# A graph-attention edge loop rewritten for pairs of tiles, with all gathered rows added by TensorE

## The chip, the core and the metric

The kernel runs on one core of a Trainium2 chip. The core has five engines, each with its own in-order instruction queue: TensorE (PE, with its weight loads shown as PEld), VectorE (DVE), ScalarE (ACT), GpSimd (POOL) and SyncE (SP). They meet only through semaphores. The metric is the device time of one execution in microseconds (us); less is better.

## What is computed

x has 12500 nodes of 256 features; 200000 edges are sorted by target `dst` and have 16 attributes each. The first part is a graph attention (GATv2, 4 heads of 64) on the layer-normed x, with self loops whose attributes are the mean of the node's incoming ones. The second is a mixture of four experts whose gate is another, small graph attention (131072 edges).

```python
s = x_l[src] + x_r[dst] + e_feat                 # e_feat = e_attr @ W_e.T
s = jax.nn.leaky_relu(s, NEG_SLOPE)              # 0.2
alpha = jnp.einsum('ehc,hc->eh', s, att)
amax = jax.ops.segment_max(alpha, dst, num_segments=n)
ex = jnp.exp(alpha - amax[dst])
denom = jax.ops.segment_sum(ex, dst, num_segments=n)
alpha = ex / (denom[dst] + 1e-16)
out = jax.ops.segment_sum(alpha[..., None] * x_l[src], dst, num_segments=n)
```

## The kernel before

A first stage sorts the edges into blocks of 128 target nodes (98 blocks), in **tiles** of 128 edges that belong to one block each, and computes the tables `xl_table` (x_l) and `xr_table` (x_r) in HBM. How many tiles a block needs depends on the data; the number of **groups** of four tiles is fixed at the most that can occur, 415 for the first graph, so the last groups hold only filler edges. With the reference's own draw 1613 of the 1660 tiles hold edges, and the last 47 are filler, whose indices all name one row of zeros.

The **edge loop** of the first graph (`sync_`, `pool_`, `tensor_`, `scalar_` and `vector_edges_loop` with `G1`) takes one group per step; `UNROLL` = 8 steps stand in the body of a hardware loop. In a step for group t:

- SP loads the records of the group (indices, slot in the block, attributes) and, for each of the four tiles, the 128 rows of x_r of its block (`trow`). POOL gathers the rows of x_l with four indirect DMAs (L801) into one of `SLOTS` = 4 buffers. It waits for `agg_psum`, that is for PE to have aggregated group t-4. The loop on POOL also holds the scatters of the second graph's records (L597, four per group in the first 256 groups).
- DVE makes a one-hot matrix of each tile's targets (L989). PE transposes it (`transposes`, L821); ACT copies the transposes out of PSUM (L928), turns them into a penalty of -1e30 where an edge is not a node's (`pen`, L929), and copies the transposed records (`attrT`, L931).
- PE adds x_r, the attributes' product and the gathered rows in PSUM (`sums`, L839, L842, L844: two halves of two tiles). ACT (`relus`, L938) and DVE (L1002) apply the leaky relu, DVE multiplies by `att` (L1020), reduces to 16 scores (L1030) and splits them into two bf16 parts (L1033, L1038).
- PE spreads the scores over the block's nodes and adds the penalty (`masked`: L855 and eight L860 per tile), DVE takes the maxima (L1053), updates the running maxima of the block and its falls (L1083 to L1088). PE reads the new maxima back to the edges (`edge_max`, L871); DVE subtracts them (`shift`, L994), ACT exponentiates (L943) and weighs the gathered rows (L951, 16 per group).
- PE sums the weighed rows into the block's nodes (`aggregate`, L880, L884), and DVE adds them to the block's accumulator `acc1` with the rescaled old sums (L1069, L1071).

PE's order for a step is masked(t), transposes(t+2), aggregate(t-1) tiles 0 and 1, sums(t+2) half 0, aggregate(t-1) tiles 2 and 3, sums(t+2) half 1, edge_max(t). A **register load** on DVE at the start of each step (L771) reads which blocks the tiles belong to.

After it come the **closing loop** (49 pairs of blocks: self loops, division, silu; `vector_finish`), the second graph's edge loop with the same functions (281 groups), and the experts.

## Time and profile before

| what | us |
|---|---|
| median of 3 runs | 13619.56 (13602.78 to 13624.29) |
| the profiled execution | 13638.96 |
| its span, first to last instruction | 13637.0 |
| sorting, node tables (until the edge loop's first groups) | 0 to 2753 |
| edge loop of the first graph | 2753 to 8290 |
| closing loop | 8290 to 9060 |
| edge loop of the second graph | 9060 to 12030 |
| experts | 12110 to 13637 |

All stages stand one behind the other, so the span is their sum. A share of busy time over the whole span mixes stages with different limits; the windows of one stage and the timeline of one group say more. In a timeline, the bracket behind an instruction is the time for which its engine had been idle and what ended that.

### The profile page before, as it was taken

The page shows a single profiled execution, that of the slowest core. Times are in us where ns is not written, and L with a number is a line of the kernel's source. Part 1 is how long each engine was busy: PE and PEld are TensorE (multiplying, and loading weights), DVE is VectorE, ACT ScalarE, POOL GpSimd, SP SyncE. Part 2 cuts the span into 40 slices and gives each one's busy share as a digit, 9 for nine tenths or more (in the row PEclk, how much of TensorE's full clock was granted, in tenths as well). Part 3 has the DMA queues.
Part 4 walks back from the last instruction along what each step waited for, and adds up shares of the span by engine and source line. Part 5 has one row for each costly group of instructions (what it writes and reads, how often), then busy time and mean ns, then how long its engine had stood idle before and what let it go on. Part 6 is the DMA issues. An engine that isn't in the chain of part 4 may idle for free. (4 is left out here: it accounts for less than half of the span.)

```text
span 13637.0 us, 247593 instructions
## 1 busy us (share of the span) xinstructions
PE 10071.2 (74%) x63175; PEld 8364.0 (61%) x63175; DVE 9595.1 (70%) x33927; ACT 3810.9 (28%) x12095; POOL 5704.9 (42%) x5781
## 2 busy tenths in 40 slices
PE   0000266089999999999999985359999999979999
PEld 0000022078888888888888874247777777768887
DVE  7788777088888888888888887866666666631111
ACT  0000011044555455554545542111111111112222
POOL 0477777746666666663333320013333333310000
PEclk9999866599999999999999996556666666679999
DMA  1011133123333333333333332230000000100000
GB/s 64 7 12 12 32 79 77 19 79 82 84 85 85 85 81 85 84 84 83 84 82 83 84 78 66 73 35 7 7 6 6 7 7 6 7 24 17 17 17 15
DMA packets 1057632, 662.93 MB, mean 49 GB/s; under 512 B 627178, under 2 KB 997859, under 8 KB 1056416
## 3 DMA queue, kind: packets, MB, share of 16 engines
q1 hardware_dynamic: 787182, 328.27, 9.6%
q0 software_dynamic: 203136, 264.19, 9.4%
q10 hardware_dynamic: 66610, 64.40, 1.5%
q14 instruction: 667, 5.46, 0.1%
q8 instruction: 37, 0.61, 0.0%
HBM read 556.92 MB, written 99.34 MB: 48 GB/s over the span
## 5 line engine op out<-in xcount | busy, mean ns | idle before, releaser
L801 POOL DMA_INDIRECT wide<-xl_table,rec x1660 | 1673.4, 1008 | 2496.1 <-PE bank L884 1963.1
L1053 DVE TENSOR_REDUCE tmax<-bank 128x4 f32<-128x512 f32 x2784 | 1888.7, 690 | 792.2 <-PE bank L860 661.0
L860 PE MATMUL bank<-ident_b,score_lo 128*128 128x128 bf16 x11136 | 1931.0, 252 | 0.0
L860 PE MATMUL bank<-ident_b,score_hi 128*128 128x128 bf16 x11136 | 1925.1, 252 | 0.0
L801 POOL DMA_INDIRECT wide<-gate_table,rec x1124 | 1145.9, 1019 | 1843.5 <-PE bank L880 1480.5
L533 POOL DMA_INDIRECT records<-staged_rec,staged_slot x1563 | 1681.9, 1076 | 504.8 <-issue 463.7
L839 PE MATMUL bank<-wide 128*128 128x256 f32 (+1 forms) x5568 | 1459.0, 353 | 374.2 <-DMA wide<-xl_table,rec 301.9
L951 ACT ACTIVATE wide<-wide,weight 128x65 f32<-128x65 f32 x6640 | 1685.1, 341 | 13.4
L880 PE MATMUL bank<-wide 128*128 128x260 f32 (+1 forms) x5568 | 1527.5, 369 | 136.4 <-DVE wide L1048 73.2
L1069 DVE SCALAR_TENSOR_TENSOR arena<-arena,rescale,bank 128x65 f32 x6640 | 1427.8, 275 | 252.1 <-issue 213.2
L860 PEld LDWEIGHTS bank<-ident_b,score_lo 128*128 128x128 bf16 x11136 | 1290.9, 116 | 469.8 <-issue 247.6
L855 PE MATMUL bank<-pen,ident_b 128*128 128x512 bf16 x2784 | 1264.8, 454 | 43.9 <-DVE tmax L1053 43.9
L860 PEld LDWEIGHTS bank<-ident_b,score_hi 128*128 128x128 bf16 x11136 | 1269.3, 114 | 6.4
L839 PEld LDWEIGHTS bank<-wide 128*128 128x128 f32 x5568 | 924.7, 205 | 479.0 <-issue 289.5
L597 POOL DMA_INDIRECT records<-staged_rec,staged_slot x1024 | 1025.8, 1002 | 334.0 <-issue 305.9
L465 PE MATMUL bank<-arena,ones 128*128 128x98 f32 x4 | 1.5, 469 | 1575.0 <-DVE arena L392 1575.0
L880 PEld LDWEIGHTS bank<-wide 128*128 128x128 f32 x5568 | 919.6, 208 | 277.3 <-DVE wide L1048 149.6
L842 PE MATMUL bank<-we_sb,attrT 76*128 76x256 f32 x3320 | 998.9, 382 | 0.0
L844 PE MATMUL bank<-wide,ident 128*128 128x256 f32 x3320 | 995.8, 381 | 0.0
L465 PEld LDWEIGHTS bank<-arena,ones 128*128 128x128 f32 x4 | 1.0, 310 | 1575.5 <-DVE arena L392 1329.9
L821 PE MATMUL bank<-ident,wide 128*128 128x128 f32 x2784 | 540.6, 329 | 558.8 <-DVE wide L989 421.0
L871 PEld LDWEIGHTS bank<-new_max,wide 128*128 128x128 f32 x5568 | 929.9, 244 | 24.4 <-DVE fall L1088 1.5
(224 smaller groups left out, 18298.6 us busy)
## 6 DMA issues: line engine op xcount, KB each, us to landing
wide<-xr_table SPq DMA_DIRECT2D x1660, 128.0 KB
records<-staged_rec,staged_slot POOLq DMA_INDIRECT x2587
wide<-xl_table,rec POOLq DMA_INDIRECT x1660
wide<-adst_table SPq DMA_DIRECT2D x1124, 2.0 KB
wide<-gate_table,rec POOLq DMA_INDIRECT x1124
records<-wide SPq DMA_DIRECT2D x4, 3942.5 KB, 24.5
rec<-records SPq DMA_DIRECT2D x415, 38.0 KB
xl_table<-wide ACTq DMA_DIRECT2D x49, 260.0 KB, 2.7
```

Source lines behind the costliest of these rows:

```text
L533: nc.gpsimd.indirect_dma_start(out=out_rows, out_offset=bass.IndirectOffsetOnAxis(ap=staged_slot[0:r, o, j:j + 1], axis=0), in_=staged_rec ...
L597: nc.gpsimd.indirect_dma_start(out=out_rows, out_offset=bass.IndirectOffsetOnAxis(ap=staged_slot[:, 0, j:j + 1], axis=0), in_=staged_rec2[ ...
L801: nc.gpsimd.indirect_dma_start(out=tab[:, o, j * g.width:(j + 1) * g.width], out_offset=None, in_=gathered[g], in_offset=bass.IndirectOffs ...
L839: last = nc.tensor.matmul(dst, ohT[:, o, j, :], trow[:, t.half, j * width:(j + 1) * width], start=True, stop=not is1)
L842: nc.tensor.matmul(dst, attrT[:, o, :], we_sb[:, j, :], start=False, stop=False)
L844: last = nc.tensor.matmul(dst, ident[:, :], row, start=False, stop=True)
L855: nc.tensor.matmul(bank[:, :].rearrange("p (h e) -> p h e", h=HEADS), ident_b[:, :], pj.unsqueeze(1).broadcast_to([P, HEADS, P]), start=Tr ...
L860: last = nc.tensor.matmul(bank[:, h * P:(h + 1) * P], half[:, t.half, c:c + 1].broadcast_to([P, P]), ident_b[:, :], start=False, stop=(h = ...
L880: last = nc.tensor.matmul(AGG[j % 2][:, 0:g.sums], oh[:, o, j, :], tab[:, o, j * g.width:j * g.width + g.sums], start=True, stop=True)
L951: last = nc.scalar.activation(row, row, ACT.Copy, scale=weight[:, j * HEADS + h:j * HEADS + h + 1])
L1053: nc.vector.tensor_reduce(tmax[:, j, :], MASKED[j % 2][:, :].rearrange("p (h e) -> p h e", h=HEADS), AX.X, ALU.max).then_inc(s.m_read, 1)
L1069: nc.vector.scalar_tensor_tensor(a[:, c], a[:, c], r, bank[:, c], ALU.mult, ALU.add)
```

## The change

The five loop functions of the first graph are written anew, for **pairs** of tiles that share a block:

- Tiles are rounded up to an even number per block: 439 groups in place of 415. With the same draw 1664 tiles are used, 51 of them filler (always the second of its pair), and the last 92 of 1756 are filler as well.
- SP loads two `trow` a group, one per pair. `xl_table` gets four more columns (264), the row's linear part of the score.
- The leaky relu is split: (1+0.2)/2 of the sum is linear, so its product with `att` is folded into `wl_linear`, `bl_linear` and `we_linear` (`vector_fold`, in the setup) and comes to the score by the four columns and by one small product (`linear`). (1-0.2)/2 of the absolute value is left: ACT takes Abs (`size`), DVE multiplies by `att_size`. The pass over the sums on DVE (L1002) is gone.
- The two bf16 parts of the scores go side by side into `score_split`; PE transposes it (`score_transpose`), DVE copies the result from PSUM (`turn`), and `masked` then takes four products per tile that pick one row of it, in place of eight.
- The two tiles of a pair add up in PSUM (`aggregate`: one product of 277 columns per tile; ACT copies the records' extra columns beside the rows for it). DVE scales the old sums and adds the new ones once per pair (`scale_old`, `add_new`).
- Block maxima are taken and kept once per pair (`pair_max`).
- 48 of the second graph's 64 scatter chunks stay in POOL's loop, two scatters a group in the first 384 groups (before four a group in the first 256); the other 16 chunks stand in `pool_rstd`, in the closing loop. The closing loop also has the linear part of the self loops: two more small steps on DVE per pair.

`ROWS_ON_PE` = (0, 1) says that for both pairs PE adds the gathered rows. DVE's loop body is 388 listed instructions, 675 before; that of the second graph is 462 in both kernels.

Core of the diff:

```diff
+PAIR = 2
+ROWS_ON_PE = (0, 1)
...
-        tiles = (edges + BLOCKS * (P - 1)) // P
+        self.run, self.row = run, width + extra
...
+G1 = Graph("gnn", 200000, 32, DIMS, HEADS + HEADS * (DIMS + 1), 2 + EDGE_DIM + 1, EDGE_DIM + 1, 2)
...
+G2 = Graph("ffn", 131072, 16, EXPERTS, HEADS * (EXPERTS + 1) + HEADS, 2, 0, 1)
...
-        SCATTER2_RUNS = G2.cols // G2.chunk
+        SCATTER2_CHUNKS = G2.cols // G2.chunk
+        SCATTER2_RUNS = 48
...
+            def sums(t, p):
+                o = t.slot
+                wait(pe, s.size[p] if p in ROWS_ON_PE else s.added[p], t.g)
+                if p == 0:
+                    wait(pe, s.ohT, (t.g + 1) * 3)
+                    wait(pe, s.trow[t.half], t.half_uses * 32 + 32)
+                if p in ROWS_ON_PE:
+                    wait(pe, s.tab[o], t.uses * 64 + 64)
+                for j in (2 * p, 2 * p + 1):
+                    dst = SUM[p][:, (j % 2) * FEAT:(j % 2 + 1) * FEAT]
+                    nc.tensor.matmul(dst, ohT[:, o, j, :], trow[:, t.half, p * FEAT:(p + 1) * FEAT],
+                                     start=True, stop=False)
+                    last = nc.tensor.matmul(dst, attrT[:, o, :], we_sb[:, j, :], start=False,
+                                            stop=p not in ROWS_ON_PE)
+                    if p in ROWS_ON_PE:
+                        row = tab_rows(o)[:, j, HEADS:g.width].rearrange("p (h d) -> p h d", h=HEADS)[:, :, 0:DIMS]
+                        last = nc.tensor.matmul(dst, ident[:, :], row, start=False, stop=True)
+                last.then_inc(s.s_psum[p], 1)
...
+            def linear(t):
+                wait(pe, s.ohT, (t.g + 1) * 3)
+                wait(pe, s.agg_read, (t.g - 2) * PAIR)
+                nc.tensor.matmul(LINEAR, attrT[:, t.slot, :], we_linear[:, :], start=True,
+                                 stop=True).then_inc(s.linear, 1)
...
+            def score_transpose(t):
+                wait(pe, s.split, t.g + 1)
+                nc.tensor.transpose(SCORE_T, score_split[:, t.half, :], ident_b[:, :]).then_inc(s.scoreT_psum, 1)
...
+            def masked(t, j):
+                for h in range(HEADS):
+                    c = j * HEADS + h
+                    last = nc.tensor.matmul(MASKED[j % 2][:, h * P:(h + 1) * P],
+                                            select[:, c:c + 1].broadcast_to([2 * GROUP * HEADS, P]), scoreT[:, t.half, :], start=False, stop=(h == HEADS - 1))
+                last.then_inc(s.m_psum, 1)
...
+            def aggregate(t, p):
+                o = t.slot
+                wait(pe, s.agg_read, t.g * PAIR + (p - 1))
+                for j in (2 * p, 2 * p + 1):
+                    pe.wait_ge(s.pay, t.g * GROUP + (j + 1))
+                    last = nc.tensor.matmul(AGG[p][:, 0:g.acc], oh[:, o, j, :],
+                                            tab[:, o, j * g.row + HEADS:(j + 1) * g.row],
+                                            start=(j % 2 == 0), stop=(j % 2 == 1))
+                last.then_inc(s.agg_psum, 1)
...
+            def body(t, left):
+                start = isinstance(t.g, int) and t.g == 0
+                penalty(t, 0)
+                penalty(t, 1)
+                wait(pe, s.scoreT, t.g + 1)
+                masked(t, 0)
+                masked(t, 1)
+                if left >= 2:
+                    transposes(t.near(2))
+                for j in (2, 3):
+                    penalty(t, j)
+                    masked(t, j)
+                if left >= 1:
+                    linear(t.near(1))
+                if not start:
+                    aggregate(t.near(-1), 0)
+                if left >= 2:
+                    sums(t.near(2), 0)
+                if not start:
+                    aggregate(t.near(-1), 1)
+                edge_max(t)
+                if left >= 2:
+                    sums(t.near(2), 1)
+                if left >= 1:
+                    score_transpose(t.near(1))
...
+            def size(t, q):
+                c = slice(q * 512, (q + 1) * 512)
+                if q in ROWS_ON_PE:
+                    wait(act, s.split, t.g)
+                    wait(act, s.s_psum[q], t.g + 1)
+                else:
+                    wait(act, s.added[q], t.g + 1)
+                nc.scalar.activation(sums_sb[:, c], SUM[q][:, :] if q in ROWS_ON_PE else sums_sb[:, c],
+                                     ACT.Abs).then_inc(s.size[q], 1)
...
+            def body(t, left):
+                start = isinstance(t.g, int) and t.g == 0
+                if not start:
+                    exponent(t.near(-1))
+                    weigh_rows(t.near(-1), (0, 1))
+                if left >= 1:
+                    size(t.near(1), 0)
+                if left >= 2:
+                    copies(t.near(2))
+                if not start:
+                    weigh_rows(t.near(-1), (2, 3))
+                if left >= 1:
+                    size(t.near(1), 1)
+                rescales(t)
...
+            def weigh(t, q):
+                wait(v, s.size[q], t.g + 1)
+                l4 = sums_sb[:, q * 512:(q + 1) * 512].rearrange("p (j f) -> p j f", f=FEAT)
+                n.add(nc.vector.tensor_tensor(l4, l4, att_size[:, :].unsqueeze(1).broadcast_to([P, 2, FEAT]), ALU.mult))
...
+            def total(t):
+                sc = score[:, t.slot, :]
+                wait(v, s.linear, t.g + 1)
+                wait(v, s.tab[t.slot], t.uses * 64 + 64)
+                n.wait()
+                n.add(nc.vector.tensor_tensor(tile_base[:, :].rearrange("p (j h) -> p j h", h=HEADS),
+                                              LINEAR.rearrange("p (j h) -> p j h", h=HEADS),
+                                              tab_rows(t.slot)[:, :, 0:HEADS], ALU.add))
+                n.link(nc.vector.tensor_reduce(sc, sums_sb[:, :].rearrange("p (c d) -> p c d", d=DIMS), AX.X, ALU.add))
+                n.link(nc.vector.tensor_tensor(sc, sc, tile_base[:, :], ALU.add))
+                n.link(nc.vector.tensor_copy(score_split[:, t.half, 0:GROUP * HEADS], sc))
+                nc.vector.tensor_tensor(score_split[:, t.half, GROUP * HEADS:], sc, score_split[:, t.half, 0:GROUP * HEADS],
+                                        ALU.subtract).then_inc(s.split, 1)
...
+            def turn(t):
+                wait(v, s.scoreT_psum, t.g + 1)
+                nc.vector.tensor_copy(scoreT[:, t.half, :], SCORE_T).then_inc(s.scoreT, 1)
...
+            def scale_old(t, regs, p):
+                wait(v, s.rescale, t.g + 1)
+                wait(v, s.agg_read, t.g * PAIR + p)
+                a = rows_of(regs, p)[:, 0:g.sums].rearrange("p (h d) -> p h d", h=HEADS)
+                r = rescale[:, t.slot, p * HEADS:(p + 1) * HEADS].unsqueeze(2).broadcast_to([P, HEADS, g.dims + 1])
+                n.add(nc.vector.tensor_tensor(a, a, r, ALU.mult))
...
+            def add_new(t, regs, p):
+                wait(v, s.agg_psum, t.g * PAIR + (p + 1))
+                a = rows_of(regs, p)
+                nc.vector.tensor_tensor(a, a, AGG[p][:, 0:g.acc], ALU.add).then_inc(s.agg_read, 1)
...
+            def body(t, left):
...
+                u, b = t.near(1), t.near(-1)
+                if not start:
+                    shift(b)
+                if left >= 1:
+                    add_rows(u, 0)
+                tile_max(t, range(GROUP))
+                if left >= 1:
+                    add_rows(u, 1)
+                wait(v, s.m_read, t.g * GROUP + GROUP)
+                tm = tmax[:, :, :].rearrange("p (q j) h -> p q j h", j=2)
+                n.add(nc.vector.tensor_tensor(pair_max[:, :, :], tm[:, :, 0, :], tm[:, :, 1, :], ALU.max))
+                if not start:
+                    scale_old(b, before_regs, 0)
+                wait(v, s.me_psum, t.g - (SLOTS - 1))
+                wait(v, s.rescale, t.g - (SLOTS - 1))
+                n.wait()
+                maximum(t, regs, 0)
+                if left >= 1:
+                    weigh(u, 0)
+                n.wait()
+                maximum(t, regs, 1)
+                if not start:
+                    add_new(b, before_regs, 0)
+                n.wait()
+                falls(t)
+                if not start:
+                    scale_old(b, before_regs, 1)
+                if left >= 1:
+                    weigh(u, 1)
+                    total(u)
+                if not start:
+                    n.wait()
+                    add_new(b, before_regs, 1)
+                if left >= 3:
+                    onehots(t.near(3))
+                if left >= 1:
+                    turn(u)
...
+            late = SCATTER2_CHUNKS - SCATTER2_RUNS
+            with pool.Fori(0, late) as k:
+                for i, parts in enumerate(((0, 1, 2), (3, 4, 5), (6, 7))):
+                    power(k * 3 + i)
+                    for o in parts:
+                        pool_scatter2(pool, k + (SCATTER2_RUNS + 1), o)
+            for q in range(3 * late, PAIRS):
+                power(q)
...
+                n.link(nc.vector.scalar_tensor_tensor(s, s, -1.0, s, ALU.mult, ALU.max))
+                n.link(nc.vector.tensor_tensor(s, s, att_size[:, :].unsqueeze(1).broadcast_to([P, 2, FEAT]), ALU.mult))
                 n.link(nc.vector.tensor_reduce(col(24), heads(s), AX.X, ALU.add))
+                n.link(nc.vector.tensor_tensor(col(24), col(24), nxl[:, o, :, 0:HEADS], ALU.add))
+                n.link(nc.vector.tensor_tensor(col(24), col(24),
+                                               banks[6 + o][:, 0:2 * HEADS].rearrange("p (t h) -> p t h", t=2),
+                                               ALU.add))
```

**PE, a step before**, from the last tile of `aggregate` to the read-back of the maxima (`wide` holds the gathered rows, `trow` and the one-hot matrices; `bank` is PSUM):

```order
L880 MATMUL bank<-wide 128x260 [waits aggregate_read_gnn,weighted_gnn]
L884 MATMUL bank<-rec,wide 128x17
L839 MATMUL bank<-wide 128x256 [waits sum_used_gnn]
L842 MATMUL bank<-we_sb,attrT 128x256
L844 MATMUL bank<-wide,ident 128x256
L839 MATMUL bank<-wide 128x256
L842 MATMUL bank<-we_sb,attrT 128x256
L844 MATMUL bank<-wide,ident 128x256
L871 MATMUL bank<-new_max,wide 128x4 [waits new_max_gnn]
```

**PE, the same place now** (staging as above; `scoreT` is the transposed pair of score halves):

```order
L933 MATMUL bank<-new_max,wide 128x4 [waits new_max_gnn]
L933 MATMUL bank<-new_max,wide 128x4 x3
L890 MATMUL bank<-wide 128x256 [waits gathered_0_gnn,sizes_ready_1_gnn]
L892 MATMUL bank<-we_sb,attrT 128x256
L896 MATMUL bank<-wide,ident 128x256
L890 MATMUL bank<-wide 128x256
L892 MATMUL bank<-we_sb,attrT 128x256
L896 MATMUL bank<-wide,ident 128x256
L909 MATMUL bank<-ident_b,score_split 32x128 [waits score_split_gnn]
L116 ISA
L915 MATMUL bank<-pen,ident_b 128x512 [waits masked_read_gnn] x2
L922 MATMUL bank<-scoreT,select 128x128 [waits scoreT_ready_gnn]
```

The maxima's read-back (L871, now L933) has moved ahead of the second half of the sums; behind these stands the score transpose, and behind that, waiting for DVE's copy, the first products of the next step.

**ACT, a step before:**

```order
L943 ACTIVATE weight<-shifted 128x16 [waits shifted_gnn]
L951 ACTIVATE wide<-wide,weight 128x65 [waits weight_gnn]
L951 ACTIVATE wide<-wide,weight 128x65 x7
L113 REGISTER_ALU
L928 COPY wide<-bank 128x512 [waits edge_max_in_psum_gnn,onehotT_in_psum_gnn]
L929 ACTIVATE pen<-bank 128x512
L931 COPY attrT<-bank 76x128
L951 ACTIVATE wide<-wide,weight 128x65 x8
```

**ACT, a step now:**

```order
L1009 ACTIVATE weight<-shifted 128x16 [waits shifted_gnn]
L1017 ACTIVATE wide<-wide,weight 128x65 [waits weight_gnn]
L1017 ACTIVATE wide<-wide,weight 128x65 x7
L1004 ACTIVATE staged_attr<-bank 128x512 [waits sum_in_psum_0_gnn,score_split_gnn]
L990 COPY wide<-bank 128x512 [waits edge_max_in_psum_gnn,onehotT_in_psum_gnn]
L991 ACTIVATE pen<-bank 128x512
L992 COPY attrT<-bank 76x128
L994 COPY wide<-rec 128x4x17
L1017 ACTIVATE wide<-wide,weight 128x65 x8
```

The pass over the first half of the sums (L938, now L1004) stood ahead of the weights and stands now between the weighed rows of the first two tiles and the copies.

**DVE, the end of a step before and the start of the next:**

```order
L1071 TENSOR_TENSOR arena<-arena,bank 128x17
L989 TENSOR_TENSOR wide<-iota,rec 128x512 [waits aggregate_in_psum_gnn,records_0_gnn]
L771 TENSOR_LOAD gate_rows
L994 TENSOR_TENSOR shifted<-score,bank 128x16 [waits edge_max_in_psum_gnn]
L1053 TENSOR_REDUCE tmax<-bank 128x4 [waits masked_in_psum_gnn] x2
```

**DVE, the same place now:**

```order
L1125 TENSOR_TENSOR arena<-arena,bank 128x277 [waits aggregate_in_psum_gnn,vector_step_done]
L1057 TENSOR_TENSOR wide<-iota,rec 128x512 [waits aggregate_in_psum_gnn,records_7_gnn]
L1102 COPY scoreT<-bank 32x128 [waits scoreT_in_psum_gnn]
L824 TENSOR_LOAD gate_rows
L1062 TENSOR_TENSOR shifted<-score,bank 128x16 [waits edge_max_in_psum_gnn]
L1107 TENSOR_REDUCE tmax<-bank 128x4 [waits masked_in_psum_gnn] x4
```

Behind the one-hot matrices the copy of the transposed scores has come, ahead of the register load and the shift.

## Rows read from the trace of the kernel before

**Rows 1.** The page: busy time, share and instructions of each engine.

```profile
PE 10071.2 (74%) x63175; PEld 8364.0 (61%) x63175; DVE 9595.1 (70%) x33927; ACT 3810.9 (28%) x12095; POOL 5704.9 (42%) x5781
```

**Rows 2.** Busy time by stage: the first graph's edge loop, the closing loop, the second graph's loop.

```profile
2753.00:8290.00 5537.00, 5089.03 (x36890) 4461.64 (x36891) 4887.89 (x18650) 2768.14 (x9534) 2703.93 (x2768) 0.98 0.31 82
8290.00:9060.00 770.00, 281.66 (x894) 187.79 (x893) 590.42 (x1404) 119.67 (x300) 33.79 (x49) 0.50 0.30 69
9060.00:12030.00 2970.00, 2716.82 (x17984) 2307.55 (x17984) 1944.69 (x9279) 427.17 (x1125) 1145.88 (x1124) 0.64 0.10 7
```

**Rows 3.** Single lines of the source: count, ns min/median/max, first and last start.

```profile
L1030 DVE TENSOR_REDUCE score<-staged_attr x415: 1205/1211/1219, 2753.6 to 8273.8; 128x16 f32<-128x1024 f32 x139
...
L771 DVEq TENSOR_LOAD <-gate_rows x416: 345/599/643, 2755.1 to 8286.8; - x139
```

**Rows 4.** Timeline of one group on PE and POOL: start, duration, engine, line.

```profile
6003.92 0.95 POOL L801 DMA_INDIRECT wide<-xl_table,rec  x1 [0.30 <-issue]
...
6007.74 0.67 PE L839 MATMUL bank<-wide 128*128 128x256 f32 x2 [0.66 <-DMA wide<-xl_table,rec]
...
6010.20 0.40 PEld L880 LDWEIGHTS bank<-wide 128*128 128x128 f32 x2
...
6011.62 0.30 PEld L839 LDWEIGHTS bank<-wide 128*128 128x128 f32 x2
...
6012.68 0.98 POOL L801 DMA_INDIRECT wide<-xl_table,rec  x1 [2.66 <-PE bank L884]
...
6014.12 1.07 PEld L871 LDWEIGHTS bank<-new_max,wide 128*128 128x128 f32 x8
...
6015.03 0.18 PEld L855 LDWEIGHTS bank<-pen,ident_b 128*128 128x128 bf16 x1
...
6016.62 0.96 POOL L801 DMA_INDIRECT wide<-xl_table,rec  x1 [0.30 <-issue]
```

**Rows 5.** Timeline of the same group on DVE and ACT.

```profile
6002.71 0.17 DVE L994 TENSOR_TENSOR shifted<-score,bank 128x16 f32<-128x16 f32 x1
...
6002.91 0.22 ACT L943 ACTIVATE weight<-shifted 128x16 f32<-128x16 f32 x1 [0.49 <-DVE shifted L994]
...
6003.15 2.03 ACT L951 ACTIVATE wide<-wide,weight 128x65 f32<-128x65 f32 x8
...
6005.09 0.56 ACT L928 COPY wide<-bank 128x512 f32<-128x512 f32 x1
...
6006.04 0.25 ACT L931 COPY attrT<-bank 76x128 f32<-76x128 f32 x1
...
6006.19 2.03 ACT L951 ACTIVATE wide<-wide,weight 128x65 f32<-128x65 f32 x8
...
6013.82 1.31 ACT L938 ACTIVATE staged_attr<-bank 128x512 f32<-128x512 f32 x2 [1.20 <-DVE score_hi L1033]
```

**Rows 6.** Timeline where the unrolled loop body ends and starts again.

```profile
4129.85 1.21 DVE L1030 TENSOR_REDUCE score<-staged_attr 128x16 f32<-128x1024 f32 x1
...
4136.37 0.17 DVE L994 TENSOR_TENSOR shifted<-score,bank 128x16 f32<-128x16 f32 x1 [3.32 <-issue]
...
4136.66 0.42 PEld L821 LDWEIGHTS bank<-ident,wide 128*128 128x128 f32 x4 [2.65 <-issue]
...
4146.30 1.21 DVE L1030 TENSOR_REDUCE score<-staged_attr 128x16 f32<-128x1024 f32 x1
```

**Rows 7.** The same point in the second graph's loop.

```profile
9325.50 0.69 DVE L1053 TENSOR_REDUCE tmax<-bank 128x4 f32<-128x512 f32 x1 [3.28 <-issue]
```

**Rows 8.** Timeline among the last groups of the first graph.

```profile
8105.66 0.96 POOL L801 DMA_INDIRECT wide<-xl_table,rec  x1 [0.30 <-issue]
...
8111.92 0.67 PE L839 MATMUL bank<-wide 128*128 128x256 f32 x2 [3.10 <-DMA wide<-xl_table,rec]
```

**Rows 9.** Groups by line, closing loop; then the start of the edge loop.

```profile
L1314 DVE TENSOR_TENSOR small<-max,small 128x8 f32<-128x8 f32 x49 | 8.2, 167 | 1.7
...
2708.88 0.69 DVE L1670 CAST gate_rows<-arena 128x1024 bf16<-128x1024 f32 x1 [332.90 <-POOLq L548]
```

446 lines of the change are left out of this document (282 added, 164 removed).

## The prediction

> **What bounds the kernel now.** I read the page's busy shares first [rows 1]: TensorE 74%, VectorE 70%, no engine full. The windows by stage [rows 2] show why the whole-span shares mislead: in the first graph's edge loop TensorE is busy 5089 of 5537 us and VectorE 4888, at a granted clock of 0.98 (the 2.4 GHz level), while the second graph's loop runs at 0.64 with VectorE at two thirds. Nearly all of the change lies in the first of these, so its time per group is what has to be forecast.
>
> The loop's length is that between the first and last score reduction [rows 3]: 2753.6 to 8273.8, 5520 us for 414 steps, 13.33 a step. Three kinds of step make it up. A typical one lasts from one last gather issue to the next, 6003.92 to 16.62 us, that is 12.70 [rows 4]. Every eighth crosses the end of the unrolled body and lasts 4129.85 to 46.30 = 16.45 [rows 6], 3.75 more. The last twelve or so gather only the zero row, which lands later: 8105.66 to 8111.92 = 6.26 from issue [rows 8] against 6003.92 to 6007.74 = 3.82 [rows 4]. Sum: 414 x 12.70 = 5258, 51 x 3.75 = 191, 12 x 2.44 = 29, together 5478; 42 us stay unexplained.
>
> What ends last in a typical step is a ring through POOL. The gathered rows land and PE starts the sums (0.66 idle, ended by the DMA), does the half in 2.46 (6007.74 to 10.20), the last two aggregates until their end is seen by POOL at 12.68 (2.66 idle, ended by PE), POOL issues four gathers by 16.62, and the last lands 3.8 later [rows 4]. PE is close behind: 12.70 less 0.66 idle is 12.0 of work. So a change must shorten both PE's work and this ring.
>
> **The change, part by part.** *PE's work falls.* Eight score products per tile become four, and eight small products for the records' columns (L884) go. From the loop's rows, PE keeps two halves of sums at 2.46 to 2.5 each [rows 4], two pairs of aggregates, 1.42 a pair before (10.20 to 11.62) and about 0.93 without the second product, edge_max 0.91 (14.12 to 15.03) [rows 4], and masked, transposes and the small products, which I put at 2.6 from what remains of a step before, halved where the products halve. Sum 5.0 + 1.86 + 0.91 + 2.6 + 0.2 = about 10.6.
>
> *VectorE's work falls too*, by the passes L1002 and the four-per-tile accumulations: from 11.8 (4888 by 415) and the register load to about 9.3 a step, an estimate. ACT stays near 7 (2768 by 415 is 6.7) [rows 2]. No engine alone needs 12 us.
>
> *But the order closes a new ring.* The first products of a step now wait for `turn`, turn for the score transpose, and that stands behind the second half of the sums. Behind turn on VectorE are queued the register load and the shift; behind the shift ACT's exponential; behind that, in ACT's order, eight row weightings, the pass over the sums and three copies, the last of which lets PE begin `sums` two groups ahead; behind these aggregate, edge_max, the other sums, the score transpose, turn. No step in it can start early. Its length, link by link:
> - register load and shift behind turn: load 0.60 [rows 3] and about 0.24 around it (nothing shows turn itself; bounds 0.6 and 0.9): 0.84
> - shift to exponential 0.20, exponential to rows 0.24 (6002.71, 2.91, 3.15) [rows 5]
> - eight rows, 6003.15 to 5.09: 1.93 [rows 5]
> - Abs of half the sums. It isn't in the trace: two Relu passes of the same size take 1.31, 0.65 each, the highest bound; copies of the same size come 0.48 apart (6005.09 to 6.04, two of them), the lowest. I take 0.50, near the copies [rows 5]
> - three copies, 6005.09 to 6.04 and 0.25 for the last: 1.20 [rows 5], then 0.12 until PE moves
> - sums of the first pair 2.49, aggregate 0.93, edge_max 0.91, sums of the second 2.50 (11.62 to 14.12) [rows 4]: 6.83
> - score transpose until VectorE can read it: 0.49 (nearest: the shift follows edge_max, bounds 0.3 and 0.6)
>
> 0.84 + 0.44 + 1.93 + 0.50 + 1.20 + 0.12 + 6.83 + 0.49 = **12.35 us a step**. All bounds at one end give 11.9 and 12.7; as they are independent, 12.15 to 12.6 is likely. It is longer than PE's 10.6. The old ring through POOL is at 12.4 if the landing stays at 3.8 (aggregate's end to sums 4.7 + issues 3.94 + landing 3.8), and shorter if the two row loads that vanish ease the landing; both together give the same figure, so I don't add.
>
> *The number of steps rises* from 415 to 439 by the rounding to pairs. Steps 438 x 12.35 = 5409. The body still ends every eight groups: 52 x 3.75 = 195. The last 23 groups hold filler alone, of which some 20 wait for the later landing by about 2.4 each: 48. The 51 filler tiles within the blocks slow a landing now and then: 10 (0 to 40). Sum 5662, against 5478 by the same working: **+184**. For the loop to be as fast as now, a step would have to take (5478 - 253) / 438 = 11.93.
>
> *The rest.* The closing loop gets two small steps of VectorE per pair and their links, 49 x 2 x 0.2 = +20, from the same kind of step at 0.167 [rows 9]; VectorE is the one that its windows show fullest [rows 2]. The second graph's 256 late scatters lie on POOL there, five or six to a pair of 770 / 49 = 15.7 us and each of about the 1 us that a gather's issue takes [rows 4], with POOL busy 34 of 770 us now: hidden. The setup's fold and the four wider columns lie ahead of the 332.90 us that VectorE waits for POOL [rows 9]: hidden. Scatters in the edge loop (two a step, where four are now) leave POOL idle in its ring; no cost. The second graph's loop and the experts do not change.
>
> Profiled execution 13,639 + 184 + 20 = 13,843; the median is 19 lower, 13,824: **13,820**.
>
> **The stall at the body's end** needs a word, since it is 195 of these us. The trace shows VectorE's first instruction behind the branch 3.32 late without any releaser, and PE then idle 2.65 [rows 6]; the second graph's shorter body has the same 3.28 [rows 7]. The Trainium skill ("Runtime: NRT & Kernel Launch", section "Instruction fetch mechanics") says that an engine holds two pages, 512 instructions for VectorE, and that a taken branch to a target outside these forces a fetch. By that rule the new body of 388 instructions would not stall, and the second graph's body of 462 shouldn't now; it does, so the trace speaks against the rule here.
>
> **Rivals.**
> - *(a) The stall goes*, as VectorE's body shrinks from 675 to 388 instructions and fits whole where it is held. For: the body is the only thing that changes. Against: 462 did not do it [rows 7]. It would give 13,820 - 195 = 13,625. 9%.
> - *(b) The ring is looser than I read it*, and PE's work binds: the copies come early enough since ACT is half idle, the landing is shorter with half the row loads. PE's 10.6 and a usual half microsecond of idle on each side give 11.6: 438 x (12.35 - 11.6) = 330 less, 13,490. For: every busy sum falls by a tenth or more. Against: the ring is one of in-order queues. 13%. It is decided at 11.93 us a step.
> - *(c) The other way: TensorE's clock.* PE will be idle 1.0 to 1.7 us in each step, ahead of the sums. In steps with more idle time the loop of the second graph is granted 0.64, between 1.2 and 2.4 GHz [rows 2], this one 0.98. If the clock fell to 0.8 in a third of the steps, PE's 6.83 in the ring would grow by a quarter there, 146 x 1.7 = 250 more, 14,070; for good, over 14,500. Against: at the body's end PE idles 2.65 without lasting harm [rows 6]. 4%.
> - *(d) The forecast*: the new ring binds at 12.15 to 12.6, 13,730 to 13,930 (438 x 0.25 = 110 up, 88 down). 72%.
> - 2% are left for a setup that isn't hidden.
>
> **How the numbers follow.** The likeliest is (d), 13,820. Its range with the filler's bounds is 13,710 to 13,950. To hold 8 in 10 it has to reach (a), whose own spread below 13,625 is some 35: 13,590 to 13,950, leaving out (b), (c). A measurement can tell about 0.2%, 27 us, from no change. Faster by more than that: (b) and a little of (a), 0.16. Within it: most of (a), 0.06. Slower: (d), (c) and the rest, 0.78.
>
> **What would show it.** The period of the score reduction at 12.35 in typical steps; PE's idle ahead of the sums ended by ACT's copy of `attrT`, not by the DMA, at about 1 us; VectorE's wait for turn ended by PE's score transpose; POOL idle between its gathers; 3.3 us behind each branch; 439 reductions. It is wrong if the sums start on a DMA, if the period is under 12, if the branch costs nothing, or if the granted clock of the loop is under 0.95.

## The result, and the profile after

The changed kernel takes 13962.09 us, median of 3 runs (13921.61 to 13965.99), against 13619.56 before: a ratio of 1.0246 (95% interval 1.0214 to 1.0278). The profiled execution is one of 13965.99 us with a span of 13964.3, 327 longer than before. The forecast had the sign and the chain of waits that sets a typical step. It was 142 us short of the median, and the time lies 12 us above its range.

The page's busy shares (columns as in [rows 1]) and the windows of the three stages of [rows 2]:

```profile
PE 10495.9 (75%) x56876; PEld 8047.0 (58%) x56876; DVE 8754.8 (63%) x26773; ACT 3897.8 (28%) x13135; POOL 5777.5 (41%) x5973
```

```profile
2759.00:8631.00 5872.00, 5414.24 (x29771) 4015.03 (x29771) 4015.09 (x11381) 2842.55 (x10495) 2490.98 (x2656) 0.95 0.25 63
8631.00:9443.00 812.00, 329.29 (x1157) 251.54 (x1158) 617.20 (x1518) 131.16 (x333) 332.61 (x361) 0.50 0.29 66
9443.00:12344.00 2901.00, 2665.35 (x17927) 2266.71 (x17925) 1934.46 (x9233) 423.42 (x1118) 1126.55 (x1116) 0.66 0.09 7
```

VectorE lost 840 us of work and TensorE gained 425, most of it in the first loop, whose windows say the same, although the forecast had TensorE's work per step fall to 10.6 us. A granted clock of 0.95 there in place of 0.98 is the first sign of something not in the sum. The score reduction, the answer to [rows 3], gives the loop's length:

```profile
L1093 DVE TENSOR_REDUCE score<-staged_attr x439: 1207/1209/1212, 2758.9 to 8630.7; 128x16 f32<-128x1024 f32 x147
```

2758.9 to 8630.7 is 5871.8 us for 438 steps, against 5520.2 for 414: 352 more, where the whole span gained 327. The closing loop, from the last reduction to the second graph's first maxima, grew by 10 (802 to 812), and the second graph's loop, whose code is the same, was 40 shorter (2941 to 2901). Over all kernels below that loop took 2890 to 2967 with the same code. Each kernel has one profile, so chance can't be told from an effect of the build: both with one pair's rows on TensorE took 2962 and 2967, the changed kernel and its variants with both pairs' rows there 2890 to 2917. No run tests why.

One typical step on all engines, from one `turn` to the next (answers to [rows 4, 5]):

```profile
5546.72 0.21 DVE L1102 COPY scoreT<-bank 32x128 bf16<-32x128 bf16 x1 [1.52 <-PE bank L909]
...
5547.48 0.17 DVE L1062 TENSOR_TENSOR shifted<-score,bank 128x16 f32<-128x16 f32 x1 [0.55 <-issue]
...
5547.69 0.22 ACT L1009 ACTIVATE weight<-shifted 128x16 f32<-128x16 f32 x1 [6.05 <-DVE shifted L1062]
...
5547.93 2.03 ACT L1017 ACTIVATE wide<-wide,weight 128x65 f32<-128x65 f32 x8
...
5549.87 0.57 ACT L1004 ACTIVATE staged_attr<-bank 128x512 f32<-128x512 f32 x1
...
5550.35 0.57 ACT L990 COPY wide<-bank 128x512 f32<-128x512 f32 x1
...
5551.30 0.25 ACT L992 COPY attrT<-bank 76x128 f32<-76x128 f32 x1
...
5551.60 0.70 PE L890 MATMUL bank<-wide 128*128 128x256 f32 x2 [0.53 <-ACT attrT L992]
...
5554.31 1.09 PE L942 MATMUL bank<-wide 128*128 128x277 f32 x4
...
5555.24 0.95 PE L933 MATMUL bank<-new_max,wide 128*128 128x4 f32 x8
...
5556.05 0.68 PE L890 MATMUL bank<-wide 128*128 128x256 f32 x2
...
5556.26 0.98 POOL L860 DMA_INDIRECT wide<-xl_table,rec  x1 [5.01 <-PE bank L942]
...
5558.82 0.23 PE L909 MATMUL bank<-ident_b,score_split 128*32 128x128 bf16 x1
...
5559.09 0.21 DVE L1102 COPY scoreT<-bank 32x128 bf16<-32x128 bf16 x1 [1.32 <-PE bank L909]
```

Turn ends, the register load runs, and the shift comes 0.76 after turn; 0.21 to the exponential, 0.24 to the rows, 1.94 of rows, 0.48 of Abs; the third copy starts 0.95 after the first, and PE begins the sums 0.30 later. From there 2.71 to the second aggregate (54.31), 0.93 to edge_max, 0.81 to the second pair's sums, 2.77 to the score transpose, 0.27 to turn: 12.37 in all. POOL waits 5.01 us for PE. Typical steps alternate between 12.36 and 12.55, with a mean of 12.46. The window of one of them (columns: stretch, its length, busy us and count of PE, PEld, DVE, ACT, POOL, then the granted clock, the DMA share and GB/s) has TensorE busy for 12.01 of 12.57 us:

```profile
5542.39:5554.96 12.57, 12.01 (x70) 8.99 (x69) 9.12 (x27) 6.49 (x24) 5.84 (x6) 1.00 0.25 67
```

At the end of the unrolled body (answers to [rows 6]) VectorE's shift comes 3.95 us behind its last instruction, where 0.55 is usual, and TensorE then has idled 3.43 us:

```profile
5499.40 1.21 DVE L1093 TENSOR_REDUCE score<-staged_attr 128x16 f32<-128x1024 f32 x1
...
5503.53 0.21 DVE L1102 COPY scoreT<-bank 32x128 bf16<-32x128 bf16 x1 [1.32 <-PE bank L909]
...
5507.69 0.17 DVE L1062 TENSOR_TENSOR shifted<-score,bank 128x16 f32<-128x16 f32 x1 [3.95 <-issue]
...
5508.01 0.63 PE L875 MATMUL bank<-ident,wide 128*128 128x128 f32 x4 [3.43 <-DVE shifted L1062]
...
5515.33 1.21 DVE L1093 TENSOR_REDUCE score<-staged_attr 128x16 f32<-128x1024 f32 x1
...
5529.98 1.21 DVE L1093 TENSOR_REDUCE score<-staged_attr 128x16 f32<-128x1024 f32 x1
```

The two reductions behind it follow after 15.93 and 14.65, not after one long step. Windows of the same place, columns as above, show why:

```profile
5508.00:5509.00 1.00, 0.99 (x6) 0.58 (x6) 1.00 (x2) 0.97 (x5) 0.16 (x1) 0.85 0.03 1
5509.00:5515.00 6.00, 6.00 (x21) 4.29 (x21) 4.56 (x16) 5.42 (x20) 0.00 (x0) 0.50 0.00 0
5515.00:5516.00 1.00, 1.00 (x4) 0.83 (x4) 0.97 (x3) 0.00 (x0) 0.00 (x0) 0.73 0.00 0
5516.00:5517.00 1.00, 1.00 (x6) 0.87 (x5) 0.90 (x4) 0.00 (x0) 0.00 (x0) 1.00 0.00 0
```

Here TensorE runs at the 1.2 GHz level (0.50) for 6.8 us. Of the 50 body ends ahead of the last 32 steps, 22 have 6.8 us at this level, 27 have 10.2 us, and one has none. The same windows of the kernel before, where it had idled 2.65 us [rows 6], show 3.4:

```profile
4137.00:4138.00 1.00, 1.00 (x7) 0.63 (x6) 1.00 (x3) 1.00 (x5) 0.74 (x1) 0.54 0.21 70
4138.00:4140.00 2.00, 2.00 (x18) 1.73 (x17) 1.07 (x2) 2.00 (x8) 1.65 (x2) 0.50 0.03 1
4140.00:4141.00 1.00, 1.00 (x7) 0.90 (x6) 0.75 (x4) 1.00 (x5) 0.29 (x1) 0.75 0.02 1
```

Over the loop the medians of the two steps are 16.43 and 14.70, that is 6.2 more than two typical steps.

Last, the tail of filler groups (answer to [rows 8]):

```profile
8562.90 1.21 DVE L1093 TENSOR_REDUCE score<-staged_attr 128x16 f32<-128x1024 f32 x1
...
8578.07 1.19 PE L890 MATMUL bank<-wide 128*128 128x256 f32 x2 [2.17 <-DMA wide<-xl_table,rec]
...
8579.80 1.21 DVE L1093 TENSOR_REDUCE score<-staged_attr 128x16 f32<-128x1024 f32 x1
```

Steps of 16.9 with 2.2 us of idle time ended by the gather, and the sums again at half the clock (the products of L890 1.19 in place of 0.68).

### The profile page after: what moved, and what is told of

It reads as the page before. It is cut to its first block and busy times, and to the rows that moved or that the text cites. A ratio compares the mean times of both kernels' runs of the same rounds, so it can differ in the third digit from the quotient of the medians.

```text
span 13964.3 us, 217763 instructions
## 1 busy us (share of the span) xinstructions
PE 10495.9 (75%) x56876; PEld 8047.0 (58%) x56876; DVE 8754.8 (63%) x26773; ACT 3897.8 (28%) x13135; POOL 5777.5 (41%) x5973
## 5 line engine op out<-in xcount | busy, mean ns | idle before, releaser
L1017 ACT ACTIVATE wide<-wide,weight 128x65 f32<-128x65 f32 x7024 | 1784.8, 343 | 14.2
L890 PE MATMUL bank<-wide 128*128 128x256 f32 x3512 | 1167.7, 415 | 246.3 <-ACT attrT L992 168.5
L942 PE MATMUL bank<-wide 128*128 128x277 f32 x3512 | 1062.1, 427 | 2.3 <-ACT wide L1017 2.3
L1274 PE MATMUL bank<-ident_b,score_lo 128*128 128x128 bf16 x4496 | 971.8, 293 | 0.0
L1274 PE MATMUL bank<-ident_b,score_hi 128*128 128x128 bf16 x4496 | 966.3, 292 | 0.0
L890 PEld LDWEIGHTS bank<-wide 128*128 128x128 f32 x3512 | 633.1, 199 | 480.0 <-ACT attrT L992 186.1
L1926 DVE SCALAR_TENSOR_TENSOR staged_rec<-bank,gate_t,staged_rec 128x256 f32<-128x256 f32 x392 | 171.7, 480 | 1032.5 <-PE bank L1886 1032.5
L1274 PEld LDWEIGHTS bank<-ident_b,score_lo 128*128 128x128 bf16 x4496 | 621.1, 138 | 256.6 <-issue 217.2
L892 PEld LDWEIGHTS bank<-we_sb,attrT 76*128 76x128 f32 x3512 | 699.8, 199 | 104.9
L896 PEld LDWEIGHTS bank<-wide,ident 128*128 128x128 f32 x3512 | 690.5, 197 | 108.0
L942 PEld LDWEIGHTS bank<-wide 128*128 128x128 f32 x3512 | 667.9, 201 | 118.5 <-issue 3.3
```

The costliest lines, as they stand in the source:

```text
L890: nc.tensor.matmul(dst, ohT[:, o, j, :], trow[:, t.half, p * FEAT:(p + 1) * FEAT], start=True, stop=False)
L892: last = nc.tensor.matmul(dst, attrT[:, o, :], we_sb[:, j, :], start=False, stop=p not in ROWS_ON_PE)
L896: last = nc.tensor.matmul(dst, ident[:, :], row, start=False, stop=True)
L942: last = nc.tensor.matmul(AGG[p][:, 0:g.acc], oh[:, o, j, :], tab[:, o, j * g.row + HEADS:(j + 1) * g.row], start=(j % 2 == 0), stop=(j % ...
L1017: last = nc.scalar.activation(row, row, ACT.Copy, scale=weight[:, j * HEADS + h:j * HEADS + h + 1])
L1274: last = nc.tensor.matmul(bank[:, h * P:(h + 1) * P], half[:, t.half, c:c + 1].broadcast_to([P, P]), ident_b[:, :], start=False, stop=(h = ...
```

## The experiments

Each is timed in several rounds against the kernel before; "loop" is the time from the first to the last score reduction of its profile, a "typical step" the usual distance of two reductions away from the body's end.

### Turn behind the register load

```diff
+                turn(t)
                 if not start:
                     shift(b)
...
                 if left >= 3:
                     onehots(t.near(3))
-                if left >= 1:
-                    turn(u)
```

> The changed kernel with VectorE's copy of the transposed scores (turn) moved behind the register load of the next step, so that the load runs while TensorE is still at the second pair's sums. Theory A (the ring turn, register load, shift, ACT, sums, score transpose sets the step, 12.46 us in the trace): the shift follows turn at once, 0.65 us less in the ring; the ring through POOL's gathers (11.9 by the trace) is next, so a typical step of 11.9 to 12.0 and 200 to 250 us less than the changed kernel's 13,962. Theory B (the gathers' ring or TensorE's own work sets the step, and the wait for turn is slack): 12.4 to 12.5 a step as now, within 30 us of 13,962.

Measured 13583.69 us (13573.4 to 13607.75), ratio to before 0.9965 (0.9952 to 0.9979): 378 less than the changed kernel, and slightly faster than the kernel before. The typical step is 11.93, as theory A had it. This accounts for 0.53 x 385, some 200 us. What holds the step now is not what theory A named next, the ring through POOL's gathers: in the steps inside the bodies TensorE idles 0.12 us of 11.91 in the mean, so that its own work fills them. The window of nearly the whole loop has it busy for 97%:

```profile
2750.00:8200.00 5450.00, 5265.46 (x29568) 3928.02 (x29569) 3927.14 (x11307) 2824.03 (x10426) 2487.13 (x2648) 0.97 0.26 68
```

The rest came where nobody had looked: the two steps at the body's end are 13.49 and 13.06, 2.7 above two typical ones instead of 6.2, another 53 x 3.5 = 185.

```profile
5290.75 1.21 DVE L1093 TENSOR_REDUCE score<-staged_attr 128x16 f32<-128x1024 f32 x1
...
5296.92 0.21 DVE L1102 COPY scoreT<-bank 32x128 bf16<-32x128 bf16 x1 [3.37 <-issue]
5297.06 0.15 DVE L1062 TENSOR_TENSOR shifted<-score,bank 128x16 f32<-128x16 f32 x1
...
5297.19 0.61 PE L922 MATMUL bank<-scoreT,select 32*128 32x128 bf16 x8 [1.82 <-DVE scoreT L1102]
...
5305.25 1.21 DVE L1093 TENSOR_REDUCE score<-staged_attr 128x16 f32<-128x1024 f32 x1
```

VectorE's late start (3.37 before turn here) is as long as ever, but it begins while TensorE still has the second pair's sums to do. TensorE then idles 1.82 us, not 3.43. In the changed kernel the branch stood behind turn, so all of it lay in the ring. The low clock is rarer as well: 20 of 50 body ends have none, and one had none before.

### The score transpose ahead of the second pair's sums

```diff
                 edge_max(t)
-                if left >= 2:
-                    sums(t.near(2), 1)
                 if left >= 1:
                     score_transpose(t.near(1))
+                if left >= 2:
+                    sums(t.near(2), 1)
```

> The changed kernel with the score transpose ahead of the second pair's sums instead of behind them. Theory A (the ring through turn sets the step): turn is released 2.5 us earlier, the next ring at 11.9 (POOL's gathers) sets the step, 200 to 250 us less than 13,962. A small cost: TensorE may wait some 0.5 us for VectorE's split of the scores ahead of the transpose, which is hidden while its work is 10.6 to 11. Theory B (the order of TensorE's queue doesn't matter, its own work binds): 12.4 to 12.5 a step, within 30 us.

Measured 13865.99 (13842.17 to 13872.3), ratio 1.0165 (1.0146 to 1.0183): 96 less, half of what theory A foresaw, and the typical step stayed at 12.45, as theory B had it. Was the ring a story, then? The timeline shows another ring closed by the swap:

```profile
5389.04 1.29 DVE L1107 TENSOR_REDUCE tmax<-bank 128x4 f32<-128x512 f32 x2 [2.63 <-PE bank L922]
...
5397.73 0.23 PE L909 MATMUL bank<-ident_b,score_split 128*32 128x128 bf16 x1 [0.75 <-DVE score_split L1096]
...
5397.89 0.70 PE L890 MATMUL bank<-wide 128*128 128x256 f32 x2
```

The transpose now waits for VectorE's split (0.75), the sums stand behind the transpose, the next step's masked products behind the sums, VectorE's maxima wait 2.63 for these, and the split comes at the end of VectorE's chain behind the maxima. Two and a half us of sums lie in that ring as they did in the other. This second ring is read from the timeline; no run tests it by itself. The body's end is cheap now (medians of 13.50 and 12.45, 1 above two typical steps), but in most bodies a step in the middle takes 14.27: TensorE idles 1.31 us ahead of the transpose there, and the windows behind it show the low clock.

```profile
5524.00:5526.00 2.00, 1.77 (x7) 1.47 (x8) 1.41 (x5) 0.52 (x3) 1.42 (x2) 0.83 0.31 78
5526.00:5528.00 2.00, 2.00 (x7) 1.53 (x6) 0.00 (x0) 2.00 (x9) 1.46 (x2) 0.50 0.45 125
5528.00:5530.00 2.00, 2.00 (x14) 1.14 (x13) 0.27 (x1) 0.20 (x1) 1.63 (x2) 0.82 0.33 68
```

Summed over the eight positions, the means ahead of the tail give 103.9 us a body, 105.8 in the changed kernel: 1.9 x 53 = 101, near the 93 by which the loop is shorter.

### A small delay in the ring, and outside it

The same three passes of ScalarE, with q = 0 and, in the second kernel, q = 1:

```diff
+                if q in EXTRA:
+                    for i in range(3):
+                        nc.scalar.activation(scratch[:, 2 * i:2 * i + 2], SUM[q][:, 2 * i:2 * i + 2], ACT.Abs)
                 nc.scalar.activation(sums_sb[:, c], SUM[q][:, :] if q in ROWS_ON_PE else sums_sb[:, c],
```

> The changed kernel with three small ScalarE passes (128x2 out of the sums in PSUM, unused) ahead of its pass over the first pair's sums, a place inside the ring turn, register load, shift, ScalarE, sums, score transpose. Theory A (the ring sets the step): whatever they take, some 0.2 to 0.5 us, comes on top of each of the 438 steps, 90 to 220 us more than 13,962. Theory B (the wait for turn is slack, the gathers or TensorE set the step): ScalarE idles 6 us a step, no change.

> The same three small ScalarE passes ahead of its pass over the second pair's sums, behind the copies that release TensorE: outside the ring of theory A. Theory A: no change, within 30 us of 13,962. Rival (ScalarE's total work or its delay of the score split counts anywhere): as much more as with the passes in front.

Ahead of the first pair's pass: 14048.12 (14024.33 to 14057.18), ratio 1.0309 (1.0287 to 1.0331), 86 more. Behind the copies: 13967.7 (13964.52 to 13972.03), ratio 1.0248 (1.0226 to 1.027), 6 more. The three passes take little:

```profile
5548.50 0.26 ACT L1008 ACTIVATE scratch<-bank 128x2 f32<-128x2 f32 x3
```

The typical steps became 12.52 and 12.72, 0.17 longer, 0.17 x 438 = 74 of the 86 us. ScalarE is busy for 6.49 us of a step. On it 0.26 us of work cost 86 us in one place and nothing clear of noise in another. That shows that the chain through this place sets the typical step.

### TensorE kept busy at the body's end

```diff
                 masked(t, 1)
+                if left >= 2 and not isinstance(t.g, int) and t.rec == 0:
+                    for _ in range(30):
+                        nc.tensor.matmul(OHT[:, 0:P], ident_b[:, :], ident_b[:, :], start=True, stop=True)
                 if left >= 2:
                     transposes(t.near(2))
```

> The changed kernel with 30 small bf16 products (128x128) into a free part of PSUM in TensorE's queue once per unrolled body, where it idles 3.4 us behind VectorE's branch; their results are not used. Theory C (that idle time makes the granted clock fall to 1.2 GHz for some 6.7 us, and this costs the 2.9 us by which the two steps behind a branch are longer than the 3.3 us stall explains): the granted clock stays at 2.4 GHz there, 53 x 2.5 to 2.9, that is 130 to 150 us less than 13,962, and the step behind the branch step takes 12.5 and not 14.6. Theory D (the second step is longer since buffers ran dry in the stall): clock or not, no change, or up to 30 us more from the added products.

Measured 13869.1 (13844.91 to 13911.08), ratio 1.0172 (1.0145 to 1.0199): 93 less. Theory C named 130 to 150. The 30 products fill 1.85 us of the gap. Where they do it, the clock stays up:

```profile
5457.00:5458.00 1.00, 0.60 (x11) 0.43 (x8) 0.00 (x0) 0.00 (x0) 0.89 (x1) 1.00 0.85 255
5458.00:5459.00 1.00, 0.00 (x0) 0.00 (x0) 0.00 (x0) 0.00 (x0) 0.69 (x2) 1.00 0.38 112
5459.00:5460.00 1.00, 0.58 (x6) 0.54 (x6) 0.90 (x3) 0.66 (x3) 0.41 (x1) 1.00 0.00 0
```

That pair of steps took 15.93 and 12.65; the medians over the loop are 15.89 and 13.34. Of 50 body ends 23 show no low clock now, and their two steps take 28.3 us together; the 14 with 6.8 us at 1.2 GHz take 31.0. So about 3.4 us above two typical steps stay with the stall alone, and the 2.7 on top come and go with the clock. The products add nothing that shows, and theory D is out. Theory C missed by its size, as the clock stayed up at fewer than half of the places.

### The filler edges spread over 128 rows

```diff
-                n.link(nc.gpsimd.memset(f[:, :, 0:1], ZERO_ROW))
+                if g is G1:
+                    n.link(nc.gpsimd.iota(f[:, :, 0:1], [[1, g.tiles // 4], [0, 1]], base=0, channel_multiplier=90))
+                else:
+                    n.link(nc.gpsimd.memset(f[:, :, 0:1], ZERO_ROW))
```

> The changed kernel with filler edges that name 128 different rows of the table (90 p + t) in place of one row of zeros; no result depends on them. Theory E (gathers that all read one row land 2 us later, TensorE idles for it, and its clock falls to 1.2 GHz): the last 22 steps take about 12.5 in place of 16.9, 97 us less, and up to 30 more from the 51 filler tiles among the others: 13,830 to 13,870. Theory F (the last steps are long for another reason): within 30 us of 13,962.

Measured 13862.09 (13838.6 to 13879.17), ratio 1.0167 (1.0146 to 1.0188): 100 less. The last steps take 12.4 where they took 16.9: the last 23 are 91 us shorter, the rest of the loop 8. The clock of the tail, first of the changed kernel and then of this one:

```profile
8400.00:8600.00 200.00, 169.37 (x792) 124.17 (x791) 109.65 (x310) 77.97 (x288) 45.69 (x47) 0.81 0.32 50
```

```profile
8300.00:8500.00 200.00, 187.82 (x1057) 140.43 (x1057) 143.29 (x408) 100.36 (x373) 61.35 (x63) 0.98 0.23 64
```

The same edit on the kernel before:

> The kernel before with its filler edges spread over 128 rows of the table, nothing else. If the last 12 steps of it (16.1 us in place of 12.8) are long for the gathers of one row, they come back to 12.8: 35 to 45 us less than before, 13,580. If the kernel before had no such loss, as its ring through the gathers would suggest only for the landing (12 x 2.4), 25 to 30 less.

13551.51 (13527.68 to 13552.09), ratio 0.9946 (0.9929 to 0.9963): 68 less, more than either theory gave. Its last twelve steps fall from 15.7 to 12.8, 35 us; the typical step fell too, from 12.74 to 12.66, over 400 steps some 30 us. A part of every block's last tile is filler as well, which may be what this shows; it was not tested by itself.

### The gathered rows added by VectorE

```diff
-ROWS_ON_PE = (0, 1)
+ROWS_ON_PE = (0,)
```

> The changed kernel with the gathered rows of the second pair added by VectorE (ROWS_ON_PE = (0,)), TensorE adds those of the first alone. Theory A (the ring): the second pair's sums on TensorE are in the ring and lose two of their six products, 0.86 us; the ring falls from 12.46 to 11.6, and the next one (row loads and gathers, 11.9) sets the step: 150 to 250 us less than 13,962. Rival G (VectorE's extra pass of 0.7 us delays the score split, on which the transpose waits): 12.4 or more a step, no gain.

Measured 13764.62 (13749.82 to 13773.17), ratio 1.0095 (1.0073 to 1.0117): 197 less. The typical step is 11.52 to 11.69, 0.86 below the changed kernel's: the two products that left the ring, and even below the 11.9 at which I had put the next ring. The steps at the body's end are 16.56 and 13.37, 6.7 above, so they gave nothing back. The 197 are less than 438 x 0.86 = 377, since the tail's steps stay at 17, some steps inside the bodies are longer (their mean is 11.72) and the second graph's loop is 66 us longer in this profile.

With ROWS_ON_PE = () both pairs' rows leave TensorE:

> The changed kernel with ROWS_ON_PE = () alone: VectorE adds all gathered rows, turn stays ahead of the register load, filler as it was. Theory A (the ring): both pairs' sums are in it and lose 0.86 us each, 12.46 falls to 10.75, unless VectorE's or the gathers' ring is next at 10.9 to 11.2; with the branch and the tail unchanged 438 x 1.3 to 1.6 less: 13,270 to 13,400. Rival (VectorE's two extra passes sit ahead of ScalarE's absolute values and make its queue the bound): 11.6 or more, 13,600 and up.

Measured 13322.77 (13301.88 to 13327.69), ratio 0.9784 (0.9768 to 0.98): 639 less than the changed kernel and 297 less than before. Typical step 10.78 to 11.17, twice 0.86 below 12.46 being 10.74. One step:

```profile
5401.43 1.21 DVE L1093 TENSOR_REDUCE score<-staged_attr 128x16 f32<-128x1024 f32 x1
5401.65 0.98 POOL L860 DMA_INDIRECT wide<-xl_table,rec  x1 [2.35 <-PE bank L942]
...
5404.15 0.20 DVE L1102 COPY scoreT<-bank 32x128 bf16<-32x128 bf16 x1
...
5404.35 0.17 DVE L1062 TENSOR_TENSOR shifted<-score,bank 128x16 f32<-128x16 f32 x1
...
5404.55 0.21 ACT L1009 ACTIVATE weight<-shifted 128x16 f32<-128x16 f32 x1 [4.15 <-DVE shifted L1062]
5404.57 0.69 DVE L1075 TENSOR_TENSOR staged_attr<-bank,wide 128x512 f32<-128x512 f32 x1
```

VectorE's queue is now without a wait from the scores to the shift: turn isn't waited for any more, and TensorE's masked products wait for VectorE instead. In a window of this step VectorE is busy 9.98 of 10.80 us, with the register load on top. So it is probably VectorE's own queue that holds the step, and that it came out at twice 0.86 less is in part luck. The gathers have slack too, as POOL waits 2.35 and TensorE's sums don't need the rows. It shows in the tail: the gathers of one row are the same here, and most steps there take 10.8 to 11.2 away from the body's end, so the late landing costs next to nothing.

### Combinations

> The changed kernel with turn behind the register load, the filler edges spread over 128 rows, and 30 small products of TensorE where it waits behind VectorE's branch. Alone, the first gave 13,584, the second and third took 100 and 93 us off. If the parts are independent: the last 30 steps at 12 in place of 17 (130 us) and up to 53 x 1 at the branch: 13,400 to 13,450. If the clock and the ring were the same loss counted twice: 13,450 to 13,500 (the filler's part alone).

13478.99 (13462.5 to 13488.63), ratio 0.9888 (0.9866 to 0.9911). Against turn alone it is 105 less, which is the filler's part. The steps at the body's end are 14.95 and 11.54, 26.5 together as with turn alone (26.55), but shared out otherwise. The products stand behind the masked products, which now wait for turn, so they follow TensorE's idle time and no longer fill it: they lengthen the first step by 1.5. The low clock comes at 18 of 50 body ends in place of 30, and the second step is 1.5 shorter. The two cancel.

> Turn behind the register load, filler spread over 128 rows, and the second pair's gathered rows added by VectorE. With turn moved alone the step was 11.93 and TensorE's idle time ahead of the sums ended with a DMA. Theory H (POOL's gathers set that step: last aggregate, four issues, landing, first pair's sums): that ring doesn't hold the second pair's sums, so it stays near 11.75, 13,390 to 13,460 in all. Theory I (it is SyncE's row loads, which wait for the second pair's sums): that ring loses 0.86, a step of 11.1 to 11.3 and about 13,200.

13431.52 (13420.28 to 13460.4), ratio 0.987 (0.9853 to 0.9886), a typical step of 11.58: theory H's number within 0.2, not theory I's. The last aggregate, four issues, the landing and the first pair's sums hold the step here: between 3000 and 7000 us TensorE's wait ahead of the sums was ended by a gather 290 times, 0.63 us each.

> The same with the gathered rows of both pairs added by VectorE (ROWS_ON_PE = ()): the first pair's sums don't wait for the gathers any more, and both halves lose 0.86 us on TensorE, while VectorE has two passes of 0.7 us more (about 10.7 of the step). Theory H: the gathers' ring opens by their landing and 0.86 us, VectorE's work and its chain bind at 11 to 11.3: 13,150 to 13,250. Rival (VectorE's passes stand between the sums and ScalarE's absolute values, so its queue becomes the ring): 11.8 or more, 13,430 or slower.

13146.36 us (13140.66 to 13156.29), ratio 0.9655 (0.9638 to 0.9671), typical steps of 10.6 to 10.9, shorter than the 11 to 11.3 expected: the fastest of all, 473 us below the kernel before and 816 below the changed one.

## Why the prediction was wrong, and where it was right

**The ring** was the right mechanism: 12.35 forecast, 12.37 in the step shown and 12.46 in the mean. That the length came out so near was partly luck, as the links that were off cancel: the load and the shift took 0.76, not 0.84; the transpose until turn 0.27, not 0.49; the four stretches of TensorE 7.22, not 6.83. The 0.11 on the mean make 438 x 0.11 = 48 us. The pair of delays (86 us and 6 us) and the 0.53 that moving turn gave show that this chain set the typical step. The 0.86 of ROWS_ON_PE = (0,) agrees, but would also fit a TensorE that is full of work.

**The body's end** is the step that failed, a term that was mis-sized. The working had "52 x 3.75 = 195", read from a kernel in which TensorE idled 2.65 us, and in which its slow stretch of 3.4 us fell upon a step whose ring ran through POOL. In the new ring half of the links are TensorE's own, it idled 3.43 and ran at the 1.2 GHz level for 6.8 us. It cost 6.2: 52 x 2.45 = 127 us more than the sum had. With the clock kept up the same body end cost 3.4, near the 3.75 of the sum; the 2.7 above it are the clock's. Rival (c) named the clock, but put it into the typical steps, where only 2 of 299 ahead of the tail saw it fall; it fell where the long idle time already was. The length of one idle time doesn't settle it alone: with the transpose moved it fell inside the bodies behind 0.84 to 1.31 us, and with ROWS_ON_PE = () 46 of 299 such steps have the low clock though no single idle time of TensorE around them is over 0.61, and those steps take no longer than the others. What does settle it stays open.

**The tail** had "20 wait for the later landing by about 2.4 each: 48". 22 steps at 16.9 are 4.4 above the others, 97 us: 2.2 of it idle time, and behind it the clock at 1.2 GHz for 141 of the last 389 us. With 58 forecast for the tail and the filler among the others, 39 are missing.

48 + 127 + 39 = 214 us, and the loop was 5872 in place of 5662. Of these 210, 42 were in the forecast all the same: it added the difference of +184 to the measured time before, whose loop of 5520 held 42 that its working of 5478 did not explain. The one step that stood for all there took 12.70, where steps inside the bodies took 12.82 in the mean, which is most of the 42. So the loop was 168 above the forecast. Outside the loop the closing loop gave 10 of the 20 forecast, and the second graph's loop, forecast as unchanged, was 40 shorter in this execution. That leaves the total 123 above the forecast of 13,843 for the profiled execution, and the medians 142 above.

**That a short body would not stall** was rival (a). The Trainium skill ("Runtime: NRT & Kernel Launch", section "Instruction fetch mechanics") says that a taken branch forces a fetch if its target isn't in the current two-page window. VectorE's body of 388 instructions still starts 3.95 late here where 0.54 is usual, so rival (a) fell, as the second graph's 462 had said. The trace gives the wait as "issue" alone, so what causes it is not shown, and whether the target lay in the window isn't either.

**Rival (b)** put TensorE's work at 10.6, as the forecast did, and the step at 11.6. TensorE was busy for 11.86 of a step of 12.47 in the mean, so this sum was 1.26 short, and its idle time ahead of the sums was 0.53 and not 1.0 to 1.7. The work was still no bound here, but it was the next one: with turn moved the step stopped at 11.93. Steps of 10.8 were reached only by taking products off TensorE.

**What I had not seen** is how the ring and the stall meet. Both stood on VectorE between turn and the shift, so the branch cost its full length. Moving turn by one place in the queue, behind the load, took away 0.53 us a step and 3.5 at each branch, and with them the whole slowdown.

## What to carry to other kernels

Follow one step around all engines and write the ring down with its links, then ask of every link whether it must stand there: a register load or a branch between a wait and its consumer costs its whole length, and one place earlier it can be hidden. Work moved between engines only helps if it shortens the ring. Then add up the busiest engine's work as well, since it is the next bound: here TensorE was busy for 92% of the loop, and the ring had 0.5 us a step to give before its work filled the step. A stall is priced by the ring that it falls into, and where TensorE idles behind it, by its clock as well.

## What the runs showed of the hardware

- After 3.43 us without work TensorE was granted 1.2 GHz for 6.8 us, after 2.65 us for 3.4, and 1.85 us of small products in a gap kept it at 2.4 GHz in the place shown. With the transpose moved, a gap of 1.31 us within a step was followed by the low clock as well, while the changed kernel has steps with gaps up to 1.91 us that weren't.
- At the body's end 6.8 us at the low clock went with 2.7 us more (31.0 and 28.3 for two steps of one kernel).
- Gathers whose 128 indices all name one row landed so late that each step with four of them took 4.4 us more (16.9 and 12.5), of which 2.2 were TensorE's idle time. Spreading indices whose rows aren't used gave 100 us in the changed kernel and 68 in the one before. Where TensorE didn't wait for the rows (ROWS_ON_PE = ()), most of those steps were no longer than the others.
- VectorE's idle time behind the branch of a hardware loop is there with bodies of 675, 462 and 388 instructions alike (3.32, 3.28 and 3.95 us in the places shown, the last with 0.55 that is usual there). One of the changed kernel's 50 had 0.68.
